# ScalarE's order in the state-space scan of a decoder kernel: each decay exponential issued one place later

## The edit

Ahead of the loop ScalarE issues two decays instead of three. In step k it then issues decays 2k+2 and 2k+3 before weigh(k), where it issued 2k+3 and 2k+4. The instructions, their sizes and their waits on the scans and transposes by number are the same; only which decay stands in front of which weighing changes.

```diff
             for M in range(2):
                 skip_of(M)
-            for i in range(3):
+            for i in range(2):
                 decay(i)
             for k in range(NR):
-                for i in range(2 * k + 3, min(2 * k + 5, 2 * NR)):
-                    decay(i)
+                if k + 1 < NR:
+                    decay(2 * k + 2)
+                    decay(2 * k + 3)
                 weigh(k)
                 if k % NS == 2 and k >= NS:
                     for e in range(2):
```

## The program it belongs to

```python
dt = jax.nn.softplus(ts @ W_dt.T + b_dt)
A = -jnp.exp(A_log)

def step(state, inp):
    dt_t, B_t, C_t, u_t = inp
    dA = jnp.exp(dt_t[..., None] * A)
    state = state * dA + (dt_t * u_t)[..., None] * B_t[:, None, :]
    y = jnp.einsum('bdn,bn->bd', state, C_t)
    return (state, y)
...
y = ys.transpose(1, 0, 2) + x * D
y = y * jax.nn.silu(gate)
return y @ W_out.T
```

## Baseline

| | before |
|---|---|
| time, median of 3 runs | 1380.11 us (1377.97 to 1380.55) |
| time of the profiled execution | 1377.97 us |
| its span | 1376.2 us |
| TensorE busy | 1273.4 us (93%) |
| VectorE busy | 920.4 us (67%) |
| ScalarE busy | 730.7 us (53%) |
| GpSimd busy | 645.8 us (47%) |

### Profiler output for the unedited kernel

The page is one execution under the profiler, slowest core; times in us unless marked ns, Lnnn a source line. Parts: engine busy times, 40 slices in busy tenths (PEclk is TensorE's granted clock), DMA queues, the critical chain, the costliest instruction groups (busy, mean ns, idle before and its releaser), DMA issues.

```text
span 1376.2 us, 18312 instructions
## 1 busy us (share of the span) xinstructions
PE 1273.4 (93%) x6432; PEld 925.0 (67%) x6432; DVE 920.4 (67%) x1690; ACT 730.7 (53%) x1407; POOL 645.8 (47%) x471
## 2 busy tenths in 40 slices
PE   6996888888899989989999999999998999999996
PEld 5874766667667754444655556778787787888774
DVE  4775999999899877895545444554544465555566
ACT  5489999999988821221222233544443435444441
POOL 4128999999988702216511122633232533333221
PEclk9998999999999999999999999999999999999998
DMA  5002200040000050003100011322221122221110
GB/s 179 9 25 92 93 1 1 32 153 1 1 1 0 26 162 16 8 0 100 70 24 16 0 38 61 97 67 71 68 70 53 63 77 76 69 69 63 39 54 31
DMA packets 29641, 71.45 MB, mean 52 GB/s; under 512 B 3408, under 2 KB 3664, under 8 KB 27632
## 3 DMA queue, kind: packets, MB, share of 16 engines
q1 hardware_dynamic: 29552, 70.30, 15.7%
HBM read 68.12 MB, written 2.16 MB: 51 GB/s over the span
## 4 chain that ended last, share of the span: by engine, by line
PE 68%; DVE 11%; POOL 9%; issue 6%; ACT 4%; DMA 1%; SPq 1%; DVEq 0%; POOLq 0%; ACTq 0%
PE psum L499 9%; PE psum L501 9%; PE psum L500 9%; POOL arena L1401 7%; PE psum L916 4%; PE psum L776 4%; PE psum L943 4%; DVE arena L1671 3%; PE psum L599 3%; PE psum L770 3%; PE psum L574 3%; ACT arena L968 3%; PE psum L588 3%; PE psum L935 2%; PE psum L669 2%
## 5 line engine op out<-in xcount | busy, mean ns | idle before, releaser
L1337 POOL TENSOR_TENSOR w_split<-arena,w_split 128x512 fp32r<-128x512 f32 x128 | 168.0, 1330 | 315.3 <-ACT w_split L968 315.2
L1401 POOL TENSOR_TENSOR arena<-arena 128x1024 f32<-128x1024 f32 x128 | 300.2, 2370 | 29.7 <-DVE arena L1671 29.5
L1671 DVE TENSOR_TENSOR_SCAN arena<-psum,arena 128x512 f32<-128x512 f32 x256 | 290.6, 1202 | 15.7 <-ACT psum L968 15.5
L574 PE MATMUL psum<-prm,arena 128*128 128x128 f32 x1024 | 159.7, 285 | 58.7 <-DVE arena L1671 31.4
L574 PEld LDWEIGHTS psum<-prm,arena 128*128 128x128 f32 x1024 | 115.2, 144 | 120.2 <-issue 53.4
L968 ACT ACTIVATE arena<-psum,ssmC 128x256 f32<-128x256 f32 x448 | 179.5, 497 | 18.0 <-PE psum L574 18.0
L968 ACT ACTIVATE arena<-arena 128x512 f32<-128x512 f32 (+2 forms) x86 | 64.1, 749 | 225.1 <-DVE arena L1946 224.2
L968 ACT ACTIVATE arena<-psum 128x512 f32<-128x512 f32 (+2 forms) x164 | 92.3, 575 | 161.9 <-PE psum L776 48.0
L968 ACT ACTIVATE psum<-arena,amat 128x508 f32<-128x508 f32 x256 | 172.3, 727 | 10.0 <-DVE arena L1671 9.9
L968 ACT ACTIVATE arena<-psum,prm 128x512 f32<-128x512 f32 (+1 forms) x130 | 90.4, 707 | 133.3 <-PE psum L501 70.4
L588 PE MATMUL psum<-prm,arena 128*128 128x128 f32 x1024 | 136.3, 276 | 0.1
(11 more groups left out here) (225 smaller groups left out, 2350.7 us busy)
## 6 DMA issues: line engine op xcount, KB each, us to landing
arena<-wq SPq DMA_DIRECT2D x64, 256.0 KB, 2.5
arena<-wo SPq DMA_DIRECT2D x64, 256.0 KB, 2.9
arena<-bc_scratch SPq DMA_DIRECT2D x8, 1024.0 KB, 4.7
arena<-win SPq DMA_DIRECT2D x16, 256.0 KB, 4.1
arena<-xT SPq DMA_DIRECT2D x8, 256.0 KB, 6.0
x_tok<-xtok SPq DMA_DIRECT2D x1, 2048.0 KB, 10.7
arena<-wout SPq DMA_DIRECT2D x8, 256.0 KB, 5.9
arena<-ctxtok SPq DMA_DIRECT2D x1, 2048.0 KB, 7.9
```

Source lines behind the costliest of these rows:

```text
L574: last = nc.tensor.transpose(hT[:, c, b % 2, e, :], hst[:, (2 * k + e) % 4, b * L:(b + 1) * L], ident)
L1337: gp.tensor_tensor(out_, whole, hi.bitcast(F32), ALU.subtract).then_inc(done, 1)
L1401: gp.tensor_tensor(bu[:, i % 4, :, :], dtu[:, (2 * j + e) % 4, :].unsqueeze(1).to_broadcast([P, NG, HT]), Brep[:, q * NG:(q + 1) * NG, :], ...
L1671: v.tensor_tensor_scan(hst[:, i % 4, :], bank[decay_slot(i)][:, :], bu[:, (k // NG * 2 + e) % 4, k % NG, :], 0.0, ALU.mult, ALU.add).then_ ...
```

## A guess before measuring

It took the state loop as bound by nearly full engines, VectorE 94% and ScalarE 96% busy, with TensorE setting much of the later pace: 1380 + 6 (lost lead) - 2 (three-bank waits) = 1384 us, range 1373 to 1396.

## On the chip

The kernel now needs 1.4% more time.

| | before | after |
|---|---|---|
| median of 4 runs | 1380.20 us (1377.97 to 1380.55) | 1401.70 us (1397.98 to 1403.25) |
| ratio, 95% interval | | 1.0139 (1.0116 to 1.0162) |
| span of the profiled execution | 1376.2 us | 1400.4 us |
| granted TensorE clock, mean of the span | 0.984 | 0.977 |
| first to last scan | 134.7 to 485.9 us | 135.6 to 504.3 us |

The kernel became 1.4% slower. The granted clock of TensorE, and with it the time, differs between runs of one kernel: the 17 runs of the kernel after that are on record go from 1395.05 us (clock 0.985) to 1403.25 (0.977), the 22 of the kernel before that have their clock on record from 1376.74 (0.984) to 1383.01 (0.980). At 0.984 and 0.985 the kernel after took 1395.05 to 1396.77 us and the kernel before 1376.74 to 1378.34, some 18 us apart. The profiled run of the kernel after, at 0.977, has more clock loss in it than most.

A forecast was written before the change was run, and what follows sets the result against it.

The forecast's parts named there:

- the direction: Whole kernel: 1384 us against 1380; chances faster 0.26, same 0.24, slower 0.50.
- the mechanism: State loop: every decay comes one place later on ScalarE, so even scans lose lead and start some 0.45 us late.
- the chain scan, transposes, weighing, decay: State loop: decay ready about 2.8 us after scan 2k+1, while the two scans between need 2.31 us.
- a gap of 0.45 us: VectorE in the state loop: the even scan would start some 0.45 us late, waiting for its decay.
- the sum: Whole kernel: 1380 + 6 - 2 = 1384 us, lateness with four decay banks added, time regained with three subtracted.
- a third of the 86 states: States with four decay banks: a third of 86 lose 0.45 us each, 13 us.
- half stays: States with four decay banks: of the 13 us lost, half remains in the time, about 6 us.
- The ring of 5.1 us for two states: State loop: 2.8 us plus two scans, 2.55 us a state, below the present 2.74, so much lateness is absorbed.
- took back 2 us: Three-bank states, from 86: weighing no longer stands behind ScalarE's 9.9 us of waits; only 2 us regained, TensorE setting much pace.
- The strongest other way: State loop: 2.55 us hides under the present pace, most of 9.9 us comes off: 1374 us; no separate chance given.

## Review

### Why the prediction was wrong

The change issues each decay exponential one place later in ScalarE's order, so that the decay of the even scan 2k+4 stands behind the weighing of state k. Forecast was a small slowdown, 1384 us; measured were 1401.7 us against 1380.2, a ratio of 1.0139 (1.0116 to 1.0162).

**The cause.** VectorE waited for the decays of even scans: 80 times, 49.3 us, where it had waited 3 times, 15.5 us (14.2 us of each before the first scan). When the even scans were freed of that wait by reading a constant from PSUM, with ScalarE's new order and all its work kept, the loop from first to last scan took 351.1 us (before 351.2, after the change 368.7), and the kernel 1383.3 us; the same edit with the old order took 1378.7 us. Before, GpSimd had set the pace in much of the loop: its input terms were 43.1% of the chain that ended last from 200 to 360 us, and ScalarE 7.1%. After the change they were 5.8%, and ScalarE 40.9%; with the even scans freed GpSimd was the largest part again, 29.3%. Where ScalarE's weighing waits for the transposes, 0.95 us in one case, the decay behind it starts only after it. The Trainium skill, "Perfetto Trace Analysis", section "Per-engine timelines", calls ScalarE and VectorE strict FIFO; the trace agrees with it in that wait of 0.95 us and the gap of 0.48 us behind it.

**Right: the direction and the mechanism.** The forecast had the chain scan, transposes, weighing, decay at 2.8 us against 2.31 for the two scans between, and a gap of 0.45 us before the even scan; the trace shows that gap at 0.48 or 0.49, 30 times, 14.5 us. Forecast were 29 such gaps, 13 us, so this part of the sum was nearly right.

**Wrong: how many gaps, the term that was mis-sized.** The sum had no other gaps. The forecast let a third of the 86 states that it counted with four decay banks (they are 84) lose 0.45 us, 13 us in all, of which half stays. Measured were 80 waits in 128 states, with idle time up by 33.7 us and busy time of scans by 8.1, since the records of scans that follow each other overlap (eight of them, 1.2 us each, in 9.01 us) and every gap ends such a run. That is 41.8 us gross in place of 13. The half that stays was about right: 22.4 us came back, because VectorE no longer waits for the transposes before its own weighing (20.7 us down to 0.8) and less before it gates y (7.3 to 4.8).

**Why there are so many: a second kind of gap was not in the sum.** The forecast compared the latency of the chain with VectorE's pace and left out ScalarE's own pace. A state without VectorE's help costs ScalarE 2.65 us, a weighing and two decays back to back, and VectorE 2.34. Every fourth state VectorE does half the weighing, and the balance turns. Before, decays lay ahead and evened this out: four states took 10.23 us with no wait for a decay. With one place less, the heavy ScalarE states show as gaps of 0.33 or 0.34 us, 41 times, 13.9 us, and four states take 10.99. That these gaps come from ScalarE's pace was followed in the trace from 240 to 251 us; for the others it is read from their length. The ring of 5.1 us for two states does lie below the old pace, as was said, but that bounds only that one loop; it doesn't give back gaps of another kind.

**Wrong: the part with three banks gives nothing back.** The forecast took back 2 us there, since ScalarE had waited 9.9 us for a free bank. That wait did vanish (0.5 us), but behind state 86 ScalarE's wait for transposes rose from 5.3 to 19.3 us and VectorE's wait for decays from 1.3 to 11.0, and the stretch became 5.4 us longer. With the new order only for states 0 to 81 the kernel took 1390.9 us, 1.0079 (1.0052 to 1.0106) of before, and its last scan came 11.8 us later than before, against 18.4 with the new order everywhere. The states up to 86 took the same time in both (the first output projection starts at 381.3 us), so the 6.6 us between them belong to the new order in the states behind. TensorE at 92% busy did not hide it: it fell to 90% from 400 to 500 us.

**Not foreseen: the clock.** In the profiled executions 5 of the 24.2 us lie outside the loop, where TensorE's granted clock was 0.50 (1.2 GHz) from 640 to 652 us, against a dip to 0.65 and 0.78 from 624 to 630 us before; the lag grew there from 18.97 to 24.02 us. TensorE had the same idle gaps (1.47 and 0.78 us) ahead of it in both. The Trainium skill, "TensorE: Matmul & The Clock Gate", Part 1, says that the activity monitor runs freely and doesn't start anew with the kernel, so that where the clock changes varies between runs. The runs here agree that it varies: 17 runs of the kernel after, unchanged, had mean clocks from 0.977 to 0.985 and took 1403.25 to 1395.05 us, and at 0.984 and 0.985 they are some 18 us above the kernel before at the same clocks, close to the 18.4 by which the last scan starts later. Nor is the low clock tied to ScalarE's order alone: the same eight matmuls took 7.19 us with the new order and again with it and the even scans freed, but 3.77 with it and the even scans' factor in SBUF; in three kernels with the old order they took 3.96, 3.70 and 3.70, with the new order only in the first 82 states 4.34, and with the even decay between the halves of the weighing 3.96. With one profile of each, chance and a tie to the time at which the loop ends are not told apart.

The strongest other way that was named, 1374 us because the lateness hides, needed the decays' lead to be spare. It was not spare: with it four states passed without a wait for a decay, and without it the uneven work per state of two engines shows as gaps.

### What to carry to other kernels

When a producer's instruction is moved behind another in an in-order engine, count its lead in instructions and ask what that lead evens out: compare both the latency of the chain and the pace of each engine for the heaviest step, not the mean over steps. If the heaviest step of the producer is longer than that of the consumer, a lead of nearly zero can turn such steps into gaps, as here 41 times, even where another engine, here GpSimd, had set the pace. And freeing the consumer of the wait, with the producer's order kept, tells whether that wait is the cause.

### What the runs showed of the hardware

With the even scans' factor in an SBUF tile, a scan on VectorE with one operand in PSUM took a median of 1192 ns, and the same scan with both operands in SBUF a median of 2198 and up to 3384 ns, while GpSimd was multiplying its input terms, whose median went from 2365 to 3268 ns. The kernel took 1473.4 to 1473.6 us. The Trainium skill, "SBUF — State Buffer", section "Who interferes with whom", says that a VectorE instruction with two SBUF inputs contends with a GpSimd instruction that reads SBUF; the two durations agree, both engines slow down, and with the constant in PSUM the scans were back at 1197 ns.
